# Graph network layer on one core: edges shifted half a chunk ahead of nodes, and the sum's input moved up within each step

**Profiler page.** How to read it: one execution, slowest core, us unless ns; L and a number is a source line. 1 busy time by engine, 2 the same in 40 slices (tenths; PEclk the granted TensorE clock), 3 DMA queues, 4 the chain that set the end, 5 groups by cost and what they waited for, 6 DMA issues and landing times. The chain is left out here.

```text
span 1053.4 us, 23086 instructions
## 1 busy us (share of the span) xinstructions
PE 987.0 (94%) x6684; PEld 848.8 (81%) x6684; DVE 975.7 (93%) x3499; ACT 855.4 (81%) x2158; POOL 814.8 (77%) x510
## 2 busy tenths in 40 slices
PE   1459999999999999999999999999999999999998
PEld 0347888888888888888888888888888888888877
DVE  5789999999999999999999999999999999998742
ACT  1258888988988888888888889889889888887863
POOL 6788888888888878888888888888888888875620
PEclk9779999999999999999999999999999999999999
DMA  8765766788785654554554555555555455443221
GB/s 267 203 174 129 215 171 174 230 237 236 241 246 153 154 135 114 144 143 116 138 138 126 136 142 126 125 147 131 119 149 135 112 154 130 103 120 86 58 61 40
DMA packets 110468, 156.87 MB, mean 149 GB/s; under 512 B 24835, under 2 KB 50607, under 8 KB 110334
## 3 DMA queue, kind: packets, MB, share of 16 engines
q1 hardware_dynamic: 70358, 128.99, 38.0%
q0 software_dynamic: 37760, 25.66, 17.7%
q10 hardware_dynamic: 2216, 0.66, 0.3%
HBM read 90.61 MB, written 64.61 MB: 147 GB/s over the span
## 5 line engine op out<-in xcount | busy, mean ns | idle before, releaser
L447 POOL DMA_INDIRECT aggr_sums<-e_merged,e_index x196 | 325.7, 1662 | 59.4 <-issue 51.6
L920 PE MATMUL p_out<-wf,n_act 128*128 128x128 f32 x3136 | 366.2, 275 | 0.0
L920 PEld LDWEIGHTS p_out<-wf,n_act 128*128 128x128 f32 x3136 | 358.0, 192 | 0.0
L456 POOL TENSOR_TENSOR n_rstd<-n_var,minus_half 128x16 f32<-128x16 f32 (+3 forms) x102 | 257.7, 2537 | 90.2 <-DVE n_var L819 36.8
L522 ACT ACTIVATE n_act<-p_f,bf1e_col 128x512 f32<-128x512 f32 x392 | 255.9, 679 | 31.1 <-PE p_f L883 26.1
L436 POOL DMA_INDIRECT e_x<-in_x,e_cols x196 | 226.4, 1155 | 60.2 <-issue 59.1
L883 PE MATMUL p_f<-n_z2T_high,wf_low 128*128 128x512 f32 x392 | 208.6, 532 | 11.1 <-ACT n_act L522 8.5
L883 PE MATMUL p_f<-n_z2T_high,wf_high 128*128 128x512 f32 x392 | 155.2, 396 | 0.0
L883 PE MATMUL p_f<-n_z2T_low,wf_high 128*128 128x512 f32 x392 | 154.6, 394 | 0.0
L604 ACT ACTIVATE n_inT<-p_in 128x512 f32<-128x512 f32 x98 | 58.5, 596 | 109.6 <-PE p_in L927 106.9
L675 DVE BATCH_NORM_STATS2 n_stat<-n_x 128x6 f32<-128x256 f32 x392 | 139.9, 418 | 0.1
(11 more groups left out here) (85 smaller groups left out, 1463.5 us busy)
## 6 DMA issues: line engine op xcount, KB each, us to landing
n_x<-in_x SPq DMA_DIRECT2D x97, 256.0 KB
n_aggr<-aggr_sums SPq DMA_DIRECT2D x97, 256.0 KB, 2.7
out_dram<-n_out SPq DMA_DIRECT2D x97, 256.0 KB
aggr_sums<-zeros SPq DMA_DIRECT2D x26, 512.0 KB, 5.2
e_dst<-in_dst_rows SPq DMA_DIRECT2D x49, 256.0 KB
e_attr<-in_attr SPq DMA_DIRECT2D x48, 256.0 KB
aggr_sums<-zeros SPq DMA_DIRECT2D x12, 1024.0 KB
e_x<-in_x,e_cols POOLq DMA_INDIRECT x196
```

What stands on the lines that cost most here:

```text
L447: nc.gpsimd.indirect_dma_start(out=aggr, out_offset=bass.IndirectOffsetOnAxis(ap=e_index[0:r, s, j:j + 1], axis=0), in_=e_merged[0:r, s, j ...
L456: return nc.gpsimd.tensor_tensor(n_rstd[0:r, s, lo:hi], n_var[0:r, s, lo:hi], minus_half[0:r, 0:(hi - lo) * J].rearrange("p (a j) -> p a j ...
L920: last = nc.tensor.matmul(p_out[0:b.rows, j, :], n_act[:, k, j, 0:b.rows], wf2[:, k, :], start=False, stop=(k == KF - 1), skip_group_check ...
```

**Old kernel.**

| | us |
|---|---|
| median of 3 runs (range) | 1056.78 (1055.18 to 1059.32) |
| the profiled execution, its span | 1055.18, 1053.4 |
| PE busy | 987.0 (94%) |
| DVE busy | 975.7 (93%) |
| ACT busy | 855.4 (81%) |
| POOL busy | 814.8 (77%) |
| POOL n_rstd (L456), 102 powers | 257.7, mean 2.537 each |
| ACT n_inT (L604): idle before it, for PE p_in (L927) | 106.9 |

**Computes.**

```python
h = jnp.maximum(_layernorm(x, axis=-1), 0.0)              # x: 50000 x 128
# layer on h, with 25000 edges (src, dst sorted) and edge_attr 25000 x 128
xn = layernorm(h, g1, b1)
msg = jax.nn.relu(xn[src] + edge_attr)
aggr = jax.ops.segment_sum(msg, dst, num_segments=N)
h1 = (1.0 + eps_gin) * xn + aggr
h1 = jax.nn.relu(h1 @ Wg1 + bg1) @ Wg2 + bg2
y = h + h1
f = jax.nn.gelu(layernorm(y, g2, b2) @ Wf1 + bf1, approximate=False) @ Wf2 + bf2
return x + (y + f)
```

**Patch.** In step t the edges' part was half (t+1)%2 of chunk LEAD+(t+1)//2; it is now half t%2 of chunk LEAD+(t+2)//2, and the steps begin at -1, so one step of edge work alone stands ahead of the first block. The load of x for block 0 moves into that step. Within each step, every engine takes the node's sum path earlier: SP loads n_aggr before n_x; DVE forms n_in before the variance, n_out, the seed of p_out and n_zg; PE transposes n_in ahead of the 32 products of p_out instead of behind them; ACT copies n_inT ahead of e_merged and n_z2.

```diff
 def edges_then_nodes(...):        # the branch that does not run here
-    for t in range(0, first * NODE_TURN):
+    for t in range(-1, first * NODE_TURN):
 def edges_beside_nodes(...):
     def peeled(t):
-        step(nodes.at_step(t), edges.at_step(LEAD + (t + 1) // 2), ((t + 1) % 2,), False)
-
-    for t in range(0, nodes.count + node_lag):
+        step(nodes.at_step(t), edges.at_step(LEAD + (t + 2) // 2), (t % 2,), False)
+
+    for t in range(-1, nodes.count + node_lag):
         peeled(t)
         def block_beside(c):
-            return 2 * c.k - 2 * LEAD + 2
+            return 2 * c.k - 2 * LEAD + 1
 # SP, in step
-                if (b := node(-1)) is not None:
-                    load_x(b)
-                if (b := node(0)) is not None and b.fixed and not apart:
-                    set_to_zero(range(zero_halves_begun(b.k), zero_halves_begun(b.k + 1)))
                 if (b := node(SUMS_AT)) is not None:
                     sums = rows_of(aggr[0:N, :], b, NODES)
...
                     sp.dma_start(n_aggr[0:b.rows, b.slot(4)], sums).then_inc(q_aggr[b.slot(4)], 16)
+                if (b := node(-1)) is not None:
+                    load_x(b)
+                if (b := node(0)) is not None and b.fixed and not apart:
+                    set_to_zero(range(zero_halves_begun(b.k), zero_halves_begun(b.k + 1)))
 # SP, ahead of the branch
             half_chunk(step)
-            load_x(NODES.at_step(0)(0))
             branch(sp, 0, SP_LAG, step)
 # ACT, in step: moved from behind n_z2 to behind n_z2T_high
+                if (b := node(2)) is not None:
+                    act.wait_ge(s_tin, b.at + 1)
+                    reached(act, s_g, b.at - 1)
+                    nc.scalar.activation(n_inT[:, b.slot(2), :, 0:b.rows], p_in[:, :, 0:b.rows],
+                                         ACT.Identity).then_inc(s_inT, 1)
                 if 0 in halves and 1 in halves:
                     merged_rows(edge(3))
 # DVE, in step: moved from behind n_zg to behind variance0_of
                     variance0_of(node)
+                if (b := third) is not None:
+                    r, s = b.rows, b.slot(8)
+                    dve.wait_ge(s_nzg, b.at + 1)
+                    dve.wait_ge(s_nrstd, b.at + 1)
+                    dve.wait_ge(q_aggr[b.slot(4)], 16 * (b.uses(4) + 1))
+                    reached(dve, s_tin, b.at - 1)
+                    for j in range(J):
+                        last = nc.vector.scalar_tensor_tensor(n_in[0:r, b.slot(2), j, :], n_zg[0:r, b.slot(2), j, :],
+                                                              n_rstd[0:r, s, 1, j:j + 1], n_aggr[0:r, b.slot(4), j, :],
+                                                              ALU.mult, ALU.add)
+                    last.then_inc(s_nin, 1)
 # PE, in step: moved from behind p_out (seventh) to ahead of it
+                if (b := third) is not None:
+                    pe.wait_ge(s_nin, b.at + 1)
+                    reached(pe, s_inT, b.at)
+                    for j in range(J):
+                        last = nc.tensor.transpose(p_in[:, j, 0:b.rows], n_in[0:b.rows, b.slot(2), j, :],
+                                                   ident[0:b.rows, 0:b.rows])
+                    last.then_inc(s_tin, 1)
                 if (b := seventh) is not None:
                     pe.wait_ge(s_x2b, b.at + 1)
```

More of the change, by code:

```diff
@@ L600, in step @@
                     last.then_inc(s_z2, 1)
[L601 to L605, removed]
                 if 0 in halves and (c := edge(1)) is not None:
@@ L840, in step @@
                     last.then_inc(s_nzg, 1)
[L841 to L851, removed]
                 if 0 in halves or not halves:
@@ L922, in step @@
                     last.then_inc(s_fout, 1)
[L923 to L929, removed]
                 if 0 in halves and (c := edge(3)) is not None:
```

**Outcome.** Slower: a run takes 0.97% more time than it did.

The changed kernel takes 1067.91 us (median of 4 runs, 1066.06 to 1068.01) against 1057.3 before: ratio 1.0097, 95% interval 1.0074 to 1.0119, so about 10.3 us slower (the two medians are 10.6 apart). The profiled execution took 1065.8 us, its span is 1064.0 (1053.4 before).

The account below looks back on a forecast made before the run. PE (busy 99.16 of 100 us) and DVE (98.67) were taken to bound the middle, the gathers to pace the ramp. The terms 6.5 - 0.7 - 3.2 = +2.6, rounded to +2, gave 1058.5 us, range 1051 to 1066.

Parts of the forecast that it names:

- the middle: Long middle of the loop, PE and DVE nearly always busy: no change, up to 2 us either way.
- The sum: Whole kernel: 6.5 - 0.7 - 3.2 = +2.6 us, rounded to +2.
- the ramp: Start, paced by gathers: first p_f about 9 us later, less one n_rstd power (2.5 us) on POOL, +6.5 us.
- the end: Last steps: 0.7 us back from one more step without an edge half, 3.2 from late waits for sums.
- The orders within a step change, the work does not: Middle: n_in's earlier transposes remove a wait ACT can afford, DVE only reorders the same instructions; worth nothing.
- the rounding to +2: Sum of +2.6 us lowered to +2, since DVE has less node work to do in the ramp.
- The strongest rival: Ramp costs 9 us, early n_in delays p_out's seed and PE 0.1 us a step, 2 back: about 1074; slower 0.27.

**Why the prediction was wrong: the middle was given nothing, and DVE's order cost most of the time.**

**The main cause.** The kernel became 10.3 us slower, and most of it comes from one move on one engine: n_in, 1.05 us of work, ahead of the variance (var2), n_out and the seed of p_out on DVE. With the shift of edges against nodes alone the kernel took 1059.6 us (ratio 1.0018 to the kernel before); with the shift and that move on DVE alone it took 1066.6 (one run); the whole change takes 1067.9. With the shift and n_in moved only to just ahead of n_zg it took 1059.5. The orders of PE, ACT and SP, which were changed too, are left with 1.3 us, and that against a single run, less than the 2 us between the changed kernel's own runs.

**The sum, term by term.** The prediction had three terms: the ramp +6.5 us, the middle 0, the end -3.9. By the starts of ACT's n_gT, block by block, the changed kernel has +10.8, +3.4 and -3.6. The end was right. The ramp missed by 4.3 us: 1.4 of it comes with the shift alone, 2.9 only with the orders. So the orders within a step, which the prediction priced at nothing, bring the middle's miss and the larger part of the ramp's.

**The step that failed** was "The orders within a step change, the work does not", and so "I give the middle nothing". The work is indeed the same, and PE is 99.16% busy in both. But two steps, a pair, take 20.01 us instead of 19.92, and the delay of the blocks grows by 3.4 us from block 10 to block 85. DVE paces the pair: between blocks 30 and 80 it is idle 0.23 us a pair before and 0.24 in the changed kernel, so tenths of a microsecond in its order count. From start to next start, n_minus has 0.05 us a pair more, e_match 0.04, e_zg 0.02, and a small variance of the edges 0.02 less, which adds up to the difference. The timeline of DVE and POOL in the changed kernel, one step and the next (start, duration):

```profile
606.24 0.20 DVE L812 TENSOR_SCALAR n_minus<-n_stat 128x4 f32<-128x4 f32 x1
606.25 1.04 POOL L435 DMA_INDIRECT e_x<-in_x,e_cols  x1 [0.31 <-issue]
606.36 0.16 DVE L681 TENSOR_SCALAR n_var<-n_stat 128x4 f32<-128x4 f32 x1
...
616.42 0.16 DVE L812 TENSOR_SCALAR n_minus<-n_stat 128x4 f32<-128x4 f32 x1
616.48 0.16 DVE L681 TENSOR_SCALAR n_var<-n_stat 128x4 f32<-128x4 f32 x1
```

and in the kernel before, where no start of POOL is near:

```profile
613.34 0.16 DVE L813 TENSOR_SCALAR n_minus<-n_stat 128x4 f32<-128x4 f32 x1
613.40 0.17 DVE L682 TENSOR_SCALAR n_var<-n_stat 128x4 f32<-128x4 f32 x1
```

In the first step a gather starts on POOL with n_minus, and the next instruction of DVE follows after 0.12 us; in the other it follows after 0.06. Between 300 and 800 us a gather started within 15 ns of n_minus in every second step of the changed kernel, 25 times. In 21 of them n_minus took 0.11 to 0.13 us to the next start, in 4 the usual 0.06; no n_minus was that long without such a start, and none in the kernel before. In the same way a scatter of POOL starts in the third e_match of a chunk, in 25 of 25 chunks, and it takes 0.44 us to the next start for 0.41 before:

```profile
602.90 0.52 DVE L729 SCALAR_TENSOR_TENSOR e_match<-e_dst,e_dstf,later 128x256 f32<-128x256 int32 x1
602.96 1.58 POOL L446 DMA_INDIRECT aggr_sums<-e_merged,e_index  x1 [0.30 <-issue]
```

What ties the two engines together is var2: POOL's power (n_rstd, the variance to the power of -1/2) waits for it in every second step of the changed kernel, and the scatters and gathers follow in order, so 1.05 us of DVE work ahead of var2 moves POOL's program against DVE's:

```profile
607.79 2.31 POOL L455 TENSOR_TENSOR n_rstd<-n_var,minus_half 128x12 f32<-128x12 f32 x1 [0.51 <-DVE n_var L829]
```

Three runs bear on this. With the shift and n_zg, which waits for nothing, in n_in's place ahead of var2, the pair was 20.00 us and the kernel took 1065.7, with the same longer n_minus and e_match. With n_zg behind var2 but still ahead of n_out, n_minus was back at 61 ns, the pair 19.96 and the time 1061.2. What is left of it sits again where POOL starts, now on another small instruction of DVE:

```profile
649.15 0.20 DVE L702 SCALAR_TENSOR_TENSOR n_var<-n_var,n_stat 128x4 f32<-128x4 f32 x1
649.16 1.09 POOL L435 DMA_INDIRECT e_x<-in_x,e_cols  x1 [0.31 <-issue]
```

The third run did not win: the changed kernel with var2 put ahead of n_in took 1070.8 us, pair 20.15. There n_minus was back at 61 ns too, but n_in started 0.15 us behind var2 instead of 0.07, in every step, and why is open.

That the loss comes with 1.05 us of work ahead of var2 is shown; that a start on POOL is what lengthens DVE's instruction rests on their coincidence, and not every instruction is touched: in the kernel before a scatter starts in one of the four instructions of n_in in 49 steps between 300 and 800 us, and they take 0.26 us with it as without. The Trainium skill, "SBUF — State Buffer", section "SBUF: two separate sides", describes a port pair that a VectorE instruction (in a 2-port mode, or with two SBUF inputs beside a GpSimd instruction that reads SBUF) and a GpSimd instruction take exclusively, the loser blocked for the whole instruction of the other. Here the delay is 0.05 us beside a POOL instruction of 1.04, so the trace does not show a block of that length.

**The ramp** was put at +6.5 us: one ramp step of 9.1 less one power of 2.5 on POOL. With the shift alone the blocks came 7.9 us later, so the term was 1.4 too small, of which about 1 us may be the difference between single executions. The power was no saving at that place. It takes 1.70 us there, not the 2.5 of the mean of all powers, and in the kernel before POOL did it while it would have waited for a scatter to land anyway:

```profile
34.29 1.56 POOL L447 DMA_INDIRECT aggr_sums<-e_merged,e_index  x1 [0.30 <-issue]
...
38.74 1.70 POOL L456 TENSOR_TENSOR n_rstd<-n_var,minus_half 128x8 f32<-128x8 f32 x1
41.26 1.64 POOL L447 DMA_INDIRECT aggr_sums<-e_merged,e_index  x1 [0.82 <-DMA aggr_sums<-e_merged,e_index]
```

POOL in the changed kernel, idle time in brackets:

```profile
33.63 2.02 POOL L446 DMA_INDIRECT aggr_sums<-e_merged,e_index  x1 [0.30 <-issue]
...
37.36 1.05 POOL L435 DMA_INDIRECT e_x<-in_x,e_cols  x1 [0.31 <-issue]
43.10 1.62 POOL L446 DMA_INDIRECT aggr_sums<-e_merged,e_index  x1 [4.69 <-DMA aggr_sums<-e_merged,e_index]
```

Without the power POOL waits, and it waits longer than the power took: from the end of the scatter at 34.29 or 33.63 to the start of the next it is 5.4 us before, 7.5 in the changed kernel, 7.2 with the shift alone, and 4.9 with a second step of edges alone. With 5.4 us the shift alone would have been 1.8 us earlier here, an estimate that covers the whole 1.4. Why the landing is slower is not settled.

A ramp step isn't always worth 9 us either: a second step of edges alone moved the first p_f by 5.5. The whole change has 2.9 us more in the ramp than the shift alone (10.8 against 7.9); with the move of n_in on DVE alone it is 9.2. With the shift and n_in just ahead of n_zg, which takes as long as the shift alone, the delay at this place was already 9.4, so about 1.5 us of that differs between kernels without a difference in the time. What makes the rest is not settled; the changed kernel with var2 first still had 10.5.

**The end** was put at -3.9 us: 0.7 for one more step without edges and 3.2 for late waits for sums. The delay fell by 3.6 us in the changed kernel and by 4.1 with the shift alone (7.4 to 3.25), and PE is busy 20.00 of the 20 us from 1000 to 1020 where it was busy 17.67. This step was right.

**The sum** of the shift's parts, +2.6 us, stands beside 1.9 us measured for the shift alone. That it came so close has luck in it, as its ramp was 1.4 too small; and the rounding to +2, for less node work on DVE in the ramp, has no row behind it. The forecast was about right for the shift and left the orders out. The strongest rival, which had the early n_in hold back the seed of p_out and so PE by 0.1 us a step, had the right move and the wrong way: the seed can be held back. With n_in between n_out and the seed the kernel took 1055.4 us, ratio 0.9963 to the kernel before (0.9952 to 0.9975).

**Shift and order go together.** With the orders alone the kernel took 1204.1 us (one run), as DVE waited 49 times for n_aggr, 156.6 us in all. The shift is what makes the sums early enough.

**What to carry to other kernels.**

When an engine issues with hardly a gap, a reordering of its instructions isn't free because the sum of their durations stays: look at what each instruction behind the moved one releases on other engines, and be slow to put a microsecond of work that nobody waits for ahead of what starts another engine's program (here a 70 ns variance). With n_zg, moving it behind that variance instead of ahead took 0.05 us off the pair; with n_in, putting the variance first lost more at another place, so such a swap has to be measured. Put the moved work where the engine would wait for its own instruction to end; here 0.18 us a step could be filled between n_out and the seed, and it made the kernel 0.37% faster than before, with ACT's n_z2T_high now setting the pace once a pair. And when a saving is booked on an engine in a ramp, see in its timeline first whether it would only wait longer for the next landing.

**What the runs showed of the hardware that was not expected.**

- An instruction of DVE of 60 to 70 ns from start to next start (n_minus, a small n_var) took 0.11 to 0.13 us when an indirect DMA instruction of POOL started within 15 ns of it: 21 of 25 times for n_minus in the changed kernel between 300 and 800 us, 23 of 23 for n_var with the shift and n_zg behind var2. The four instructions of n_in (0.26 us each) were no longer with a scatter starting in them, in 49 steps of the kernel before.
- A DVE instruction that waits for the end of the one before it (the seed overwrites p_out, which n_out reads, 512 columns) starts 0.79 us behind it, an independent one 0.61.
- From the end of the same scatter instruction in the ramp (34.29 and 33.63 above) to the start of the next one, which waits for a scatter to land, it was 5.4 us in the kernel before, 4.8 with the orders alone, 6.1 to 7.5 in the eight kernels with one step of edges ahead, and 4.9 with two.
- With PE 99.16% busy in both kernels and DVE 98.67 and 98.45%, the pace still differed by 0.4% (19.92 and 20.01 us a pair): busy shares this high don't tell which kernel is faster, the length of a pair does.
